# Another order of work in the first two adjacency tiles of a two-branch graph kernel

**Trace summary.** The page is one execution under the profiler, slowest core; times in us unless marked ns, Lnnn a source line. Parts: engine busy times, 40 slices in busy tenths (PEclk is TensorE's granted clock), DMA queues, the critical chain, the costliest instruction groups (busy, mean ns, idle before and its releaser), DMA issues.

```text
span 411.6 us, 4670 instructions
## 1 busy us (share of the span) xinstructions
PE 403.0 (98%) x1747; PEld 327.8 (80%) x1747; DVE 241.1 (59%) x316; ACT 184.8 (45%) x188; POOL 0.2 (0%) x4
## 2 busy tenths in 40 slices
PE   5999999999999999999999999999999999999996
PEld 2788888888888888888888888888888888888884
DVE  3879973857746608575167554666366562846423
ACT  4769983445435324461425416234163441536112
POOL 0000000000000000000000000000000000000000
PEclk8799999999999999999999999999999999999999
DMA  8998777454455544447373482725725456340100
GB/s 262 412 346 291 277 264 268 168 189 154 161 199 204 195 162 166 193 151 255 102 261 146 115 293 64 292 102 199 260 94 212 148 198 214 119 191 0 51 2 26
DMA packets 15133, 76.20 MB, mean 185 GB/s; under 512 B 1936, under 2 KB 2192, under 8 KB 7312
## 3 DMA queue, kind: packets, MB, share of 16 engines
q1 hardware_dynamic: 12528, 71.44, 47.9%
q10 hardware_dynamic: 2592, 4.59, 3.5%
HBM read 73.93 MB, written 2.10 MB: 185 GB/s over the span
## 4 chain that ended last, share of the span: by engine, by line
PE 97%; DMA 2%; DVE 0%; ACT 0%; ACTq 0%; issue 0%; DVEq 0%
PE acc_x L576 37%; PE acc_h L576 37%; PE layer_ps L576 11%; PE layer_ps L627 8%; PE merge_ps L627 2%; DMA adj_raw<-adj_tiles 2%; PE layer_ps L682 1%; PE merge_ps L582 0%; DVE y_sb L562 0%; ACT adj_hi L249 0%; DVE act_full L557 0%; PE merge_ps L703 0%; PE acc_x L682 0%; PE spare_ps L687 0%; PE merge_ps L687 0%; ACTq L304 0%
## 5 line engine op out<-in xcount | busy, mean ns | idle before, releaser
L400 DVE TENSOR_TENSOR adj_lo<-adj_raw,adj_hi 128x2048 fp32r<-128x2048 f32 x48 | 109.4, 2289 | 60.9 <-ACT adj_hi L239 60.9
L239 ACT ACTIVATE adj_hi<-adj_raw 128x2048 fp32r<-128x2048 f32 x48 | 90.4, 1909 | 27.9 <-issue 25.5
L576 PE MATMUL acc_x<-adj_hi,feat_hi 128*128 128x512 f32 x224 | 87.5, 390 | 0.0
L576 PE MATMUL acc_x<-adj_hi,feat_lo 128*128 128x512 f32 x224 | 87.3, 390 | 0.0
L576 PE MATMUL acc_h<-adj_hi,feat_hi 128*128 128x512 f32 x224 | 87.2, 389 | 0.0
L576 PE MATMUL acc_h<-adj_hi,feat_lo 128*128 128x512 f32 x224 | 87.2, 389 | 0.0
L290 ACT ACTIVATE act_full<-layer_ps,bias 128x512 f32<-128x512 f32 x42 | 28.9, 689 | 101.6 <-PE layer_ps L627 101.4
L576 PE MATMUL acc_h<-adj_lo,feat_hi 128*128 128x512 f32 x224 | 60.1, 390 | 0.0
L576 PE MATMUL acc_x<-adj_lo,feat_hi 128*128 128x512 f32 x224 | 60.0, 389 | 0.0
L407 DVE CAST act_hi<-act_full 128x512 fp32r<-128x512 f32 x56 | 23.7, 424 | 54.9 <-ACT act_full L290 54.9
L576 PEld LDWEIGHTS acc_x<-adj_hi,feat_hi 128*128 128x128 f32 x224 | 42.0, 188 | 9.2
(11 more groups left out here) (68 smaller groups left out, 249.3 us busy)
## 6 DMA issues: line engine op xcount, KB each, us to landing
adj_raw<-adj_tiles SPq DMA_DIRECT2D x61, 1024.0 KB, 4.8
x_raw<-x SPq DMA_DIRECT2D x15, 256.0 KB, 6.8
adj_raw<-adj_tiles SPq DMA_DIRECT2D x4, 512.0 KB, 8.8
x_res<-x_t ACTq DMA_DIRECT2D x8, 256.0 KB, 3.5
y_t<-y_sb ACTq DMA_DIRECT2D x7, 256.0 KB, 2.7
adj_raw<-adj_tiles SPq DMA_DIRECT2D x3, 256.0 KB, 6.7
w_raw<-weights_t SPq DMA_DIRECT2D x1, 512.0 KB, 7.2
x_raw<-x ACTq DMA_DIRECT2D x1, 256.0 KB, 3.9
```

What stands on the lines that cost most here:

```text
L239: act.activation(adj_hi[:, t % RING, :], adj_raw[:, t % RING, :], ACT.Copy).then_inc(adj_hi_done, 1)
L400: dve.tensor_tensor(adj_lo[:, t % RING, :], adj_raw[:, t % RING, :], adj_hi[:, t % RING, :], ALU.subtract).then_inc(adj_lo_done, 1)
L576: mm = pe.matmul(banks[b][:, :], feat[:, b, kb * P:(kb + 1) * P], rows, start=(kb == 0 and not lo_tile and feat is feat_hi), stop=(kb == K ...
```

**Starting point.**

| what | value |
|---|---|
| time, median of 3 runs | 412.87 us (412.34 to 413.25) |
| profiled execution, its own time | 413.45 us |
| span of its trace | 411.6 us |
| TensorE busy (matmul) | 403.0 us, 98% |
| TensorE weight loads busy | 327.8 us, 80% |
| VectorE busy | 241.1 us, 59% |
| ScalarE busy | 184.8 us, 45% |
| DMA moved | 76.20 MB, mean 185 GB/s |

**Computes.**

```python
def _cxin_conv(x, a, eps, W, b):
    ax = a @ x
    h = ax + (1.0 + eps[0]) * ax
    for i in range(3):
        h = relu(h @ W[i].T + b[i])
    return h

h = maximum(layernorm(x), 0.0)
out1 = _cxin_conv(h, adj, eps1, W1, b1)
out2 = _cxin_conv(x2, adj, eps2, W2, b2)
return x + concatenate((out1, out2), axis=1) @ Wm.T + bm
```

**Patch.** For the first two tiles, (0,0) and (1,0), TensorE no longer goes tile by tile with x2 and then h. It multiplies x2 with both tiles, each product as soon as its piece is split, with three fills in between, and then h with both, the first half of h ahead of the second. On ScalarE and VectorE the adjacency splits of these tiles stand ahead of the steps of the first h chunk, which is normalised and split to hi in two halves with a semaphore for each. The first adjacency piece is issued by SyncE behind x2 instead of by ScalarE behind x. Ten warm-up matmuls become thirteen.

```diff
--- before.py
+++ after.py
@@ -26,7 +26,7 @@
 STAGE = 4
 LAYERS = 3
 LN_EPS = 1e-5
-WARM = 10
+WARM = 13
 X2, H = 0, 1
 
 
@@ -131,6 +131,8 @@
         std_step = sem("std_step")
         shift_done = sem("shift_done")
         norm_done = sem("norm_done")
+        half_norm_done = sem("half_norm_done")
+        half_h_hi_done = sem("half_h_hi_done")
         w_hi_done = sem("w_hi_done")
         w_lo_done = sem("w_lo_done")
         scale_done = sem("scale_done")
@@ -207,7 +209,7 @@
                 sp.dma_start(x_raw[:, c % STAGE, :], x[:, c * CHUNK:(c + 1) * CHUNK]).then_inc(x_landed[c % STAGE], 16)
 
             load_x2(0)
-            for piece in pieces(0)[1:]:
+            for piece in pieces(0):
                 load_piece(sp, 0, *piece)
             for s in range(1, 2 * TILES):
                 if s >= RING:
@@ -258,19 +260,25 @@
                 cols = slice(0, batch_cols(n))
                 act.activation(root[:, cols], variance[:, cols], ACT.Sqrt).then_inc(root_done, 1)
 
-            def normalize(c):
+            def normalize(c, nodes=range(KB_TILE)):
 
                 n = batch_of(c)
                 first = KB_TILE * BATCHES[n].index(c)
                 act.wait_ge(shift_done, n + 1)
                 if c >= 2:
                     act.wait_ge(h_lo_done, c - 1)
-                for k in range(KB_TILE):
+                for k in nodes:
                     cols = slice(k * P, (k + 1) * P)
                     col = slice(first + k, first + k + 1)
                     last = act.activation(h_full[:, c % 2, cols], x_raw[:, c % STAGE, cols], ACT.Relu,
                                           scale=rstd[:, n % 2, col], bias=shift[:, n % 2, col])
-                last.then_inc(norm_done, 1)
+                last.then_inc(norm_done if KB_TILE - 1 in nodes else half_norm_done, 1)
+
+            def split_first_h(half):
+                act.wait_ge(*((half_norm_done, 1) if half == 0 else (norm_done, 1)))
+                cols = slice(half * CHUNK // 2, (half + 1) * CHUNK // 2)
+                act.activation(feat_hi[:, H, cols], h_full[:, 0, cols], ACT.Copy).then_inc(
+                    half_h_hi_done if half == 0 else h_hi_done, 1)
 
             def split_h(c):
                 act.wait_ge(norm_done, c + 1)
@@ -302,19 +310,20 @@
 
 
             act.dma_start(x_raw[:, 0, :], x[:, 0:CHUNK]).then_inc(x_landed[0], 16)
-            load_piece(act, 0, *pieces(0)[0])
             act.wait_ge(act_scratch_set, 1)
             act.activation(act_scratch[:, 0:1], act_scratch[:, 1:2], ACT.Sqrt)
             split_x2(0)
             split_piece(0, *pieces(0)[0])
-            root_of_variance(0)
             split_piece(0, *pieces(0)[1])
             split_piece(0, *pieces(0)[2])
-            normalize(0)
-            split_h(0)
             split_piece(0, *pieces(0)[3])
+            root_of_variance(0)
             split_piece(1, *pieces(1)[0])
+            normalize(0, range(KB_TILE // 2))
+            split_first_h(0)
             split_piece(1, *pieces(1)[1])
+            normalize(0, range(KB_TILE // 2, KB_TILE))
+            split_first_h(1)
             split_x2(1)
             root_of_variance(1)
             split_piece(2, *pieces(2)[0])
@@ -477,15 +486,15 @@
             dve.memset(warm[:, :].bitcast(F32), 0.0).then_inc(warm_set, 1)
             statistics(0)
             split_x2(0)
+            split_piece(0, *pieces(0)[0])
+            split_piece(0, *pieces(0)[1])
             moments(0)
-            split_piece(0, *pieces(0)[0])
+            split_piece(0, *pieces(0)[2])
+            split_piece(0, *pieces(0)[3])
             deviations(0)
-            split_piece(0, *pieces(0)[1])
-            split_piece(0, *pieces(0)[2])
-            split_h(0)
-            split_piece(0, *pieces(0)[3])
             split_piece(1, *pieces(1)[0])
             split_piece(1, *pieces(1)[1])
+            split_h(0)
             statistics(1)
             moments(1)
             split_x2(1)
@@ -593,8 +602,6 @@
                     add_blocks(X2, t, k, n, False, banks, slot)
                     pe.wait_ge(*((adj_lo_done, s + 1) if early is None else (early_lo_done, early + 1)))
                     mm = add_blocks(X2, t, k, n, True, banks, slot)
-                    if s == 0:
-                        fill()
                 if t == TILES - 1:
                     mm.then_inc(acc_x2_done, 1)
                 if g == 0:
@@ -602,6 +609,55 @@
                     pe.wait_ge(h_lo_done, t + 1)
                 add_blocks(H, t, 0, KB_TILE, False, banks, slot)
                 add_blocks(H, t, 0, KB_TILE, True, banks, slot).then_inc(tile_used, 1)
+
+            def first_two_tiles():
+
+                def add(b, feat, adj, nodes):
+                    for kb in nodes:
+                        mm = pe.matmul(first_acc[b][:, :], feat[:, b, kb * P:(kb + 1) * P],
+                                       adj[:, 0, kb * ROWS:(kb + 1) * ROWS],
+                                       start=(kb == 0 and feat is feat_hi and adj is adj_hi), stop=False)
+                    return mm
+
+                pe.wait_ge(x2_hi_done, 1)
+                pe.wait_ge(early_hi_done, 1)
+                add(X2, feat_hi, adj_hi, (0,))
+                fill()
+                pe.wait_ge(early_hi_done, 2)
+                add(X2, feat_hi, adj_hi, (1,))
+                pe.wait_ge(x2_lo_done, 1)
+                add(X2, feat_lo, adj_hi, (0, 1))
+                pe.wait_ge(early_hi_done, 3)
+                add(X2, feat_hi, adj_hi, (2,))
+                add(X2, feat_lo, adj_hi, (2,))
+                pe.wait_ge(early_lo_done, 1)
+                add(X2, feat_hi, adj_lo, (0,))
+                fill()
+                pe.wait_ge(early_lo_done, 2)
+                add(X2, feat_hi, adj_lo, (1,))
+                pe.wait_ge(adj_hi_done, 1)
+                add(X2, feat_hi, adj_hi, (3,))
+                add(X2, feat_lo, adj_hi, (3,))
+                pe.wait_ge(early_lo_done, 3)
+                add(X2, feat_hi, adj_lo, (2,))
+                pe.wait_ge(adj_lo_done, 1)
+                add(X2, feat_hi, adj_lo, (3,))
+                fill()
+                for k, n, early in pieces(1):
+                    pe.wait_ge(*((adj_hi_done, 2) if early is None else (early_hi_done, early + 1)))
+                    add_blocks(X2, 0, k, n, False, acc, 1)
+                    pe.wait_ge(*((adj_lo_done, 2) if early is None else (early_lo_done, early + 1)))
+                    add_blocks(X2, 0, k, n, True, acc, 1)
+                pe.wait_ge(half_h_hi_done, 1)
+                add(H, feat_hi, adj_hi, (0, 1))
+                add(H, feat_hi, adj_lo, (0, 1))
+                pe.wait_ge(h_hi_done, 1)
+                add(H, feat_hi, adj_hi, (2, 3))
+                add(H, feat_hi, adj_lo, (2, 3))
+                pe.wait_ge(h_lo_done, 1)
+                add(H, feat_lo, adj_hi, range(KB_TILE)).then_inc(tile_used, 1)
+                add_blocks(H, 0, 0, KB_TILE, False, acc, 1)
+                add_blocks(H, 0, 0, KB_TILE, True, acc, 1).then_inc(tile_used, 1)
 
             def aggregate(g, t):
 
@@ -641,7 +697,8 @@
             pe.wait_ge(warm_set, 1)
             for _ in range(WARM):
                 fill()
-            for s in range(2 * TILES):
+            first_two_tiles()
+            for s in range(2, 2 * TILES):
                 first_aggregate(s)
                 if s == SECOND + 1:
                     pe.wait_ge(w_lo_done, 1)
```

**Forecast.** The prediction took TensorE to bound the kernel. Of 3.0 us won early, 0.9 us of chain advance plus 0.2 us of slack would last, 1.1 us in all, giving 411.7 us, range 410.2 to 413.1.

**Effect.** Run time stayed within half a per cent, down by 0.15%.

| | before | after |
|---|---|---|
| time, median (22 runs each) | 413.07 us (412.06 to 413.30) | 412.42 us (411.25 to 412.85) |
| ratio to before | 1 | 0.9985, 95% interval 0.9979 to 0.9991 |
| profiled execution, its own time | 413.45 us | 412.85 us |
| span of its trace | 411.6 us | 411.1 us |
| mean granted clock of TensorE | 0.991 | 0.998 |

A forecast was written before the change was run, and what follows sets the result against it.

The forecast's parts named there:

- most of the lead would not stay: TensorE wins 3.0 us by the second tile's end; 1.9 us return as waits on fourth and fifth tiles' splits.
- The chain's own advance: VectorE and ScalarE splits feeding the next tiles: the statistics that start at 16.13 us start about 0.9 us earlier.
- landed earlier than estimated: First adjacency piece: estimated to land 1.2 us earlier, with TensorE starting near 7.1 us.
- The slack of 0.2 us: Fifth tile: lo split ends at 35.90 us, TensorE reads it at 36.07; this 0.2 us counted as gain.
- The clock as the risk on the other side: New waits or gaps between pieces drop TensorE's clock again, costing 3 us, giving 414.5 us; chance of slower 0.09.

**Why the prediction was right in kind and too large in size.**

**Main cause of the outcome.** The time is set by a serial chain on ScalarE and VectorE that must finish the splits of the fourth and fifth tiles, and the change advances that chain by little: 0.57 us in the two traces (the statistics of the second h chunk start at 15.56 instead of 16.13 us, the fifth tile's lo split at 33.05 instead of 33.62), 0.65 us in the median times (412.42 instead of 413.07 us). In all five traces in which the order of the chain's later steps is untouched, VectorE's last output starts 391.77 to 391.82 us after those statistics. Moving the splits of the fourth and fifth tiles ahead of the third h chunk's steps, with TensorE's list untouched, took the changed kernel from 412.42 to 411.11 us. That it is not TensorE's early idle time or clock was shown by the old kernel with sixteen fills, whose granted clock reads 1.00 in every window up to 40 us, with matmuls 0.23 us apart where nothing holds them, and which still took 413.02 us, ratio 1.0000. What advances the chain is the load order: the old kernel with only the new loads and thirteen fills took 412.37 us, and the new order of compute alone 413.29 us, no gain (ratio 1.0002, 0.9993 to 1.0011). Sixteen fills changed nothing with the old loads; the new loads with ten fills were not run, so that the fills add nothing beside them is inferred.

That 0.57 and 0.65 lie so close is in part luck. The first is the difference of one execution each, and in three traces with the old loads and the old order the statistics started at 15.37, 15.97 and 16.13 us, 8.37 us after the first piece's split in each; the earliest of them is ahead of the changed kernel's 15.56. The gain itself rests on the 22 executions of each kernel.

**That most of the lead would not stay: right.** The prediction said that TensorE would win about 3 us by the end of the second tile and hand most of it back as waits on the fourth and fifth tiles. It won 2.33 us there (21.05 instead of 23.38 us) and ended 0.56 us ahead after the fifth tile's lo matmuls. Of the 1.77 us between, 0.87 went at the hi split of the fourth tile, 0.51 at its lo split and 0.39 at the lo split of the fifth. The 0.67 us less at the start did not matter, as the chain would have taken it back too.

**The chain's own advance: the term that was mis-sized.** The prediction had the statistics start 0.9 us earlier, from durations of the splits; the trace has 0.57. The term left out that a later load can take the first piece's place at the head of the chain. The first piece landed earlier than estimated: its split starts at 6.03 us instead of 7.76, 1.73 us and not 1.2. But ScalarE then waited 1.20 us for the third piece, at 8.50, and 0.55 us for the second tile, at 10.41, and the chain of waits of that trace begins with the load of the second tile. With the old load order and the new order of compute the same split started at 9.72 us without a wait for data, so the new load order brings the first piece earlier and the second tile later. The new order of compute then puts half of the h chunk's normalisation and split (11.42 to 12.65 us) between the second tile's two hi splits, and VectorE idles 1.00 us, until 13.73, for the second of them. With the old loads, where the first piece heads the chain, the new order takes 8.71 us from its split to the statistics and the old order 8.37. With the new loads and the old order of compute the statistics started at 15.22 us in one trace and 15.55 in another. The prediction also took VectorE to be almost without idle time from 13.85 to 36 us; it idled 2.5 us there in four waits for ScalarE, the longest 1.24 us before 21.35. The chain is the two engines together.

**The slack of 0.2 us: a reading of one execution that gave nothing.** The prediction took from the trace of before that TensorE never waits and has 0.2 us of slack at the fifth tile, and added it to the gain. Of the 0.17 us, 0.06 is what TensorE takes after that split in the changed kernel too (35.33 to 35.39), and the four matmuls behind it now take 1.21 us instead of 1.09, which uses up the rest. In that execution the two paths tied: its last output, at 407.91 us, is where both TensorE's (407.89) and the chain's (407.95) distances put it. With the splits moved ahead in the old kernel and nothing else changed, it took 411.99 us, 1.1 us less, which a TensorE that never waits could not have given. The old kernel with sixteen fills, at full clock, shows TensorE waiting for the fourth tile's lo split until 29.49 us. The times agree: executions of the old kernel at a mean granted clock of 0.990 to 0.991 took 412.99 to 413.35 us, those at 1.000 took 412.83 to 413.48. The Trainium skill, TensorE: Matmul & The Clock Gate, section What's actually happening, says that the number of matmuls at the lower clock changes from run to run of one kernel; the 0.990 to 1.000 of these 23 executions agree.

**The clock as the risk on the other side: did not come.** The prediction priced a fall of the clock in the new waits at 3 us and named 414.5 us for it; with its own 411.7 us the sum would be 414.7. The granted clock stayed at 1.00 in all windows from 5 to 40 us after the change. TensorE's longest idle time there was 0.86 us; before the change it was 3.41 us, and the matmuls behind it ran at half clock, 0.43 us apart.

**How the chance was placed.** 63% went to a gain of over 0.2% and 28% to a time within 0.2%; the ratio of 0.9985 is within 0.2%. A sum of 0.57 us would have been 0.14% of 413 and would have moved the weight there.

**What stays open.** Whether the new order of compute is worth anything once the chain is shortened. With the splits moved ahead the kernel took 411.11 us with the new order (ratio 0.9947, 0.9934 to 0.9961) and 410.87 us with the old one (0.9950, 0.9938 to 0.9962): no difference can be seen, and one of 0.3 us could not. Their two traces have TensorE's third tile at 21.10 and 21.92 us and the end as far apart, but the second is the slowest of its six executions. Why the first piece lands when it does was not isolated either. With the old load order its split started at 7.76, 7.60, 7.12 and 7.00 us in four traces, with the new load order at 6.03, 5.63, 5.35 and 5.28, though it is issued at 1.2 us in both orders. The Trainium skill, DMA: Bandwidth & Descriptors, section Queues, rings and completion order, says that each DMA engine takes turns between the queues that have work, a packet at a time. By that rule a first piece on ScalarE's queue shares its turns with the pieces on SyncE's, and one that stands ahead of them on the same queue does not; the two sets of four agree, but no run separates this rule from the smaller load on ScalarE's queue.

**What to carry to other kernels.**

When an engine is 98% busy and its lead is given back, look for the serial list on the helpers that feeds it. An offset that repeats in trace after trace (here 17.49 us from the statistics to the fifth tile's split) shows that the list is rigid; that it is also the path shows in a fixed distance to the end of the kernel (391.8 us here). Where the splits were moved ahead, that distance no longer held and the one from TensorE's third tile did (384.51 us). Then ask which load starts the list: bringing the first piece earlier helps only until a later one takes its place. Moving two splits ahead was worth 1.1 us on the old kernel and 1.3 us on the changed one, more than the new loads, fills and order together. Before reading "never waits" from a trace, compare the clock of that execution with the clocks and times of the others.

**What the runs showed of the hardware.**

The clock granted differs between executions of one kernel (a mean of 0.990 to 1.000 over 23 executions of the old one), and the record does not seem to show all of it. In the changed kernel with the old loads and ten fills, TensorE idled 2.22 us before 7.90, and its matmuls then ran 0.43 us apart until about 13.2 us, as in the trace of before; yet the windows there read 1.00:

```profile
10.00:15.00 5.00, 5.00 (x15) 3.42 (x15) 3.65 (x9) 4.00 (x8) 0.00 (x0) 1.00 1.04 403
```

```profile
10.19 0.63 PE L618 MATMUL layer_ps<-adj_hi,feat_hi 128*128 128x512 f32 x1
10.62 0.63 PE L618 MATMUL layer_ps<-adj_hi,feat_lo 128*128 128x512 f32 x1
11.05 0.63 PE L618 MATMUL layer_ps<-adj_lo,feat_hi 128*128 128x512 f32 x1
```

The distance from one matmul to the next is the second sign to read (0.43 us where the trace of before has a granted clock of 0.50 to 0.53, 0.23 where it has 1.00); which of the two is right in this trace, the runs do not show. If the distance is, some of the executions of before that are listed at 1.000 may also have had a slow stretch; the sixteen fills, whose trace has 0.23 us from the first piece on, do not depend on that record.

The last store takes a varying time: from the start of VectorE's last output to the end of the span it was 3.69 us in the trace of before (407.91 to 411.6) and 3.72 in that after (407.38 to 411.1), and between 3.65 and 3.77 in seven of the eight traces, but 2.96 us with the new loads and thirteen fills (407.04 to 410.0). That is as large as the effect under study, and a single execution of each kernel could not have settled it.
